# A two-layer recurrent kernel: helper items taken slot by slot on ScalarE and VectorE, not two slots at a time

**Trace summary.** The page is one execution under the profiler, slowest core; times in us unless marked ns, Lnnn a source line. Parts: engine busy times, 40 slices in busy tenths (PEclk is TensorE's granted clock), DMA queues, the critical chain, the costliest instruction groups (busy, mean ns, idle before and its releaser), DMA issues.

```text
span 1281.8 us, 31138 instructions
## 1 busy us (share of the span) xinstructions
PE 1173.2 (92%) x11813; PEld 760.7 (59%) x11820; DVE 803.8 (63%) x2017; ACT 674.6 (53%) x1375; POOL 818.2 (64%) x1098
## 2 busy tenths in 40 slices
PE   4899688998885979999999999999999999999997
PEld 2344455568562646665766665666666576666665
DVE  3777347723556558668658757757866865865552
ACT  2533142335412436656656656665665665666665
POOL 1778200040503577887887888878878788788886
PEclk9999679998987989999999999999999999999998
DMA  8200200022101421030130112103103013012101
GB/s 332 84 1 1 74 1 1 1 66 74 43 1 43 97 71 24 21 84 10 43 76 18 43 44 51 43 19 75 40 6 84 11 43 77 17 43 50 29 2 34
DMA packets 74752, 60.09 MB, mean 47 GB/s; under 512 B 38950, under 2 KB 69162, under 8 KB 73516
## 3 DMA queue, kind: packets, MB, share of 16 engines
q1 hardware_dynamic: 73580, 56.02, 17.0%
q0 software_dynamic: 1024, 2.09, 0.6%
HBM read 19.70 MB, written 4.72 MB: 19 GB/s over the span
## 4 chain that ended last, share of the span: by engine, by line
PE 58%; POOL 4%; ACT 3%; DVE 2%; issue 1%; DMA 1%; SPq 1%; DVEq 0%; POOLq 0%
PE S L1711 8%; PE S L1712 8%; PE S L1713 8%; PE A L1701 8%; PE O L1725 5%; PE O L1723 5%; PE O L1726 5%; PE M L1692 2%; POOL plow L1446 2%; PE M L1669 2%; PE M L1671 2%; PE M L1670 2%; PE M L1684 1%; ACT prob L1921 1%; ACT otok L1935 1%
## 5 line engine op out<-in xcount | busy, mean ns | idle before, releaser
L1446 POOL TENSOR_TENSOR plow<-prob 128x512 f16<-128x512 f32 (+3 forms) x640 | 582.6, 923 | 132.1 <-ACT prob L1921 110.3
L1921 ACT ACTIVATE prob<-S,keep_sigma 128x512 f32<-128x512 f32 (+3 forms) x640 | 383.2, 625 | 295.4 <-PE S L1713 295.3
L2021 DVE CUSTOM_DVE_ANT_0 junk<-A,mask_rows,part 128x512 bf16<-128x512 f32 (+3 forms) x384 | 249.9, 651 | 122.5 <-PE A L1701 86.5
L1723 PE MATMUL O<-V,prob 128*128 128x65 f16 x2176 | 234.1, 193 | 8.0 <-POOL plow L1446 8.0
L1725 PE MATMUL O<-V,prob 128*128 128x64 f16 x2176 | 233.8, 195 | 0.0
L1726 PE MATMUL O<-V,plow 128*128 128x65 f16 x2176 | 232.9, 192 | 0.0
L1711 PE MATMUL S<-rows 97*128 97x512 f16 (+3 forms) x640 | 223.4, 349 | 3.0 <-ACT prob L1921 2.4
L1723 PEld LDWEIGHTS O<-V,prob 128*128 128x128 bf16 x2176 | 203.5, 97 | 34.7 <-issue 6.4
L1712 PE MATMUL S<-rows 96*128 96x512 f16 (+3 forms) x640 | 222.8, 348 | 0.0
L1713 PE MATMUL S<-rows 96*128 96x512 f16 (+3 forms) x640 | 218.5, 346 | 0.0
L1725 PEld LDWEIGHTS O<-V,prob 128*128 128x128 bf16 x2176 | 202.6, 97 | 19.8 <-issue 0.3
(11 more groups left out here) (342 smaller groups left out, 1866.5 us busy)
## 6 DMA issues: line engine op xcount, KB each, us to landing
rows<-stage_rows SPq DMA_DIRECT2D x64, 256.0 KB, 3.3
V<-stage_v SPq DMA_DIRECT2D x16, 516.0 KB, 4.5
W<-in_W SPq DMA_DIRECT2D x2, 2048.0 KB
shifted<-turned SPq DMA_DIRECT2D x32, 128.0 KB, 2.2
rows<-stage_pos SPq DMA_DIRECT2D x64, 64.0 KB, 2.9
w<-in_w SPq DMA_DIRECT2D x2, 1024.0 KB
xe_rows<-zero SPq DMA_DIRECT2D x1, 1280.0 KB, 9.3
ye_rows<-xe SPq DMA_DIRECT2D x5, 256.0 KB, 3.0
```

The source lines that it names most:

```text
L1446: pool.tensor_tensor(plow[:, k % PB, 0:w], full, full.bitcast(BF16).rearrange("p (q e) -> p q e", e=2)[:, :, 1], ALU.subtract).then_inc(s_ ...
L1723: pe.matmul(both, high[:, cs, 1], vh[h][:, j, 0:HS + 1], start=(j == 0 and s == 0), stop=False, skip_group_check=True)
L1921: act.activation(prob[:, k % PB, 0:w], S[k % 2][:, 0:w], ACT.Exp, scale=sigma[:, 2 * p + h:2 * p + h + 1]).then_inc(s_exp, 1)
L2021: dve.tensor_tensor_reduce(junk[:, g % 2, 0:w], A[g % 2][:, 0:w], add, -1.0, before, ALU.add, ALU.min, out).then_inc(s_max, 1)
```

**Old kernel.**

- median of 3 runs (lowest, highest): 1285.36 us (1283.69, 1289.85)
- profiled execution: its own time, its span: 1283.69 us, 1281.8 us
- TensorE matmul busy: 1173.2 us, 92% of the span
- VectorE, ScalarE, GpSimd busy: 803.8, 674.6, 818.2 us
- mean granted TensorE clock: 0.96
- chain that ended last, by engine: PE 58%, POOL 4%, ACT 3%, DVE 2%
- one pass in the middle (from one v item to the same one a pass later: 615.99 to 719.25): 103.26 us

**Task.**

```python
q, k, v = jnp.einsum('bsx,xAnh->Abnsh', input, w)
q = q + q_bias[:, None, :]
a = jnp.einsum('bnqh,bnkh->bnqk', q, k) * h ** (-0.5)
emb = jnp.einsum('sf,fnh->nsh', sins, positional * FREQS ** (-0.5))
pos_scores = jnp.einsum('bnqh,nvh->bnqv', q, emb) * h ** (-0.5)
a = a + relative_causal(pos_scores)
mask = jnp.tril(jnp.ones((s, s), dtype=bool))
a = jax.nn.softmax(jnp.where(mask, a, NEG_INF), axis=-1)
o = jnp.einsum('bnqk,bnkh->bqnh', a, v).reshape(b, s, n * h)
out = o @ (out_kernel * (fan_in * fan_out) ** (-0.25)) + out_bias
...
x = x + s * g
```

**Patch.** In the slot loops of ScalarE and VectorE the items of slots n and n+1 were both taken after the exp (or row maximum) of slot n+1. Now the items of slot n are taken right after the exp (or row maximum) of slot n. TensorE, GpSimd and the DMA queue keep their programs.

```diff
@@ ScalarE
                 if n < ALL:
                     exps(*divmod(n, SLOTS))
                     p, at = divmod(n, SLOTS)
-                    if at % 2:
-                        for (kind, rel, c, tok) in plan[p == PAIRS - 1][at - 1] + plan[p == PAIRS - 1][at]:
-                            item(kind, rel, c, tok, p, 0)
+                    for (kind, rel, c, tok) in plan[p == PAIRS - 1][at]:
+                        item(kind, rel, c, tok, p, 0)
@@ VectorE
                     if not (last and rel == 2):
                         row_max(rel % 2, a, PRO_A + at, p, 2 * p + rel)
                     high = high if at else 0
-                    if at % 2:
-                        for (kind, rel, c, tok) in plan[last][at - 1] + plan[last][at]:
-                            item(kind, rel, c, tok, p, high)
-                            high += kind in ("q", "k", "v")
+                    for (kind, rel, c, tok) in plan[last][at]:
+                        item(kind, rel, c, tok, p, high)
+                        high += kind in ("q", "k", "v")
```

**Outcome.** The edit cost 1.1% of the run time.

The changed kernel takes 1302.37 us (median of 4 runs, 1301.57 to 1306.77) against 1287.61 us of the kernel before beside it (4 runs): ratio 1.0113, 95% interval 1.0085 to 1.0142. It is slower by 14.8 us. The profiled executions have spans of 1299.4 and 1281.8 us, 17.6 us apart. The mean granted TensorE clock is 0.961 after and 0.96 before.

The account below looks back on a forecast made before the run. The prediction took TensorE to bound the attention loop. Waits of 1.6 and about 0.2 us made 1.8 us a pass, times seven passes 12.6 us, so 1285.4 + 12.6 = 1298 us, range 1286 to 1314.

Parts of the forecast that it names:

- the sum: Attention loop: 1.6 us at slots 18 and 30 plus about 0.2 elsewhere, 1.8 us a pass, times seven passes, 12.6 us.
- TensorE bounds the loop: Attention loop, 600 to 800 us: TensorE is busy 197.20 of 200.00 us, so the question is whether the new order makes it wait.
- Small losses of about 0.15 us at slot 26: Most even slots with a ScalarE item: from S(n+3) waiting about 0.15 us to some tenths of slack; about 0.2 us a pass.
- 0.8 us at slots 18 and 30: Item and four otok copies stand between the exps, so exp(31) ends at 708.2 against 707.40: 0.8 us, twice a pass.
- Nothing won or lost on VectorE: VectorE in the attention loop: nothing is won there or on GpSimd, as both have idle time; 0 us in the forecast.
- The strongest way to the other side: Item bank and staged rows released earlier: half of TensorE's 2.8 us idle in 200 goes, about 1279 us; faster 0.08.

**Why the prediction was right, and where its steps missed.**

The prediction said 1298 us, 1286 to 1314, slower with a chance of 0.66. Measured were 1302.37 us, 14.8 us over the kernel before, where the sum said 12.6.

In what follows S(n) is the score tile of slot n, exp(n) its exponentials on ScalarE, A(n) the slot's tile of coarse scores whose row maxima VectorE takes, and an item a helper tile that TensorE makes, whose high half ScalarE takes and whose low half VectorE takes. A pass is the 80 slots of one pair of heads.

**The main cause.** An item of slot n on ScalarE is now in front of exp(n+1), but TensorE makes that item only after S(n+1) and A(n). So ScalarE, an in-order engine, idles 0.5 to 1.1 us ahead of an early item with the next scores ready (0.2 to 0.5 us ahead of an item before). Then exp(n+1) ends late, and S(n+3), which reuses its bank, finds TensorE waiting. Two runs show it. With ScalarE's half of the change alone the kernel was 1.0086 times as long, of the 1.0113 of the whole, and the weight loads of S waited 49.2 us for exps (48.7 with both halves, 15.9 before). With the full change and TensorE making S, A and items slot by slot, these waits were 1.4 us and the kernel took 0.9941 times the kernel before. The same order of TensorE with the items taken late as before gave 1.0035, so it is not a gain that merely hides the loss: the early items lose where TensorE's order is another, and gain where it is the same.

The Trainium skill, PSUM — Partial Sum Buffer, section "Engine vs sequencer instructions", says that the queues of ScalarE, VectorE and GpSimd are strict first-in first-out. The trace agrees: exp(27) began at 706.99, when the item ahead of it was served, though the last matmul of S(27) had begun at 705.21 and that of the item at 706.08.

**TensorE bounds the loop, so a wait there counts in full.** Right: between 600 and 800 us it was busy 197.20 us of 200 before and 194.59 after, both at a granted clock of 1.00.

**Small losses of about 0.15 us at slot 26, 0.2 us a pass in all.** Too small. Slot 26 lost 0.36 us; with 0.13 at slot 42 and 0.09 at slot 62 the small ones make 0.58 us a pass. The forecast took the start of exp(28), 701.21, as the time when S(29) was due. TensorE had begun S(29) 0.20 us sooner, and S(33), the other tile of the forecast, at 707.20 and not 707.40, as two rows of the kernel before show:

```profile
701.01 0.38 PE L1711 MATMUL S<-rows 97*128 97x512 f16 x1
707.20 0.38 PE L1711 MATMUL S<-rows 97*128 97x512 f16 x1
```

**0.8 us at slots 18 and 30, where four copies to otok, the attention's output, follow the item.** The size was near, 0.65 us each, but partly by luck, since two errors offset each other. At slot 30 S(33) was due 2.76 us after the start of exp(30) and not 2.96. And exp(31) ended 3.35 us after that start and not 3.74: the item was ready after 1.36 us instead of 1.52, and ScalarE's operations in a row each began 0.11 to 0.14 us before the one ahead had ended. The reading that the copies are what makes these slots dear missed in part. With ScalarE alone early and these two items put back behind the next exp, the kernel stayed at 1.01: the copies then waited 0.65 us for VectorE's reciprocals, and the weight load of A(34) 0.43 us for a row maximum. At slots 30 to 33 the loss fell to 0.15 us, and 1.02 us were lost at slots 34 to 37 instead. The two losses are not terms that can be removed by themselves.

**Nothing won or lost on VectorE, which has idle time.** This step failed. Idle time on average did not help, since VectorE's item waits for ScalarE's high half and the next row maximum stands behind it. Between slots 48 and 52 that cost 0.66 us a pass: the item waited 0.69 us, the row maximum began 1.99 instead of 0.89 us after the one before it, and A(51) waited 0.77 us on TensorE. With VectorE's half alone it was much worse, 1.0256, as ScalarE's high half then comes later still, and as two of VectorE's operations ahead of the reciprocals took 1.56 us longer. ScalarE's half alone lost 1.92 us a pass; with the 0.66 us this makes 2.58, where the full change lost 2.59.

**The sum.** It had 1.8 us a pass, where 2.59 were measured: 1.30 instead of 1.6 at slots 18 and 30, 0.58 instead of 0.2 for the small ones, 0.66 instead of nothing on VectorE, and 0.05 in small steps. That 12.6 came as near to 14.8 as it did is partly luck. The 14.8 is taken against four runs of the kernel before with a median of 1287.61 us; against the median of ten other runs of it, 1285.54 us, it would be 16.8 us, which is what the seven passes of the profiled executions show too.

**The strongest way to the other side, through item banks that come free sooner.** It exists but not in this kernel's order: there the weight loads of items waited only 2.4 us for VectorE's low half of q before. It pays where TensorE goes slot by slot. With late items those loads waited 18.9 us there, and with early items the list of waits names none, while the waits of S for exps were 1.4 us in both. So the 0.94% that early items win under that order of TensorE comes through the item bank and not through the exps.

What stays open: how the loss of VectorE's half alone divides between the order and the operations that took longer.

**What to carry to other kernels.**

When several in-order engines share a schedule, compare a job's place in the consumer's program with its place in the producer's. Here, moving it ahead in the consumers alone put their urgent work (here exp and row maximum) behind an input that was not there yet, and cost 1.1%. Moving it in all three engines at once gained 0.6%; ScalarE alone, VectorE alone, both of them, and TensorE alone each lost.

Before adding up losses slot by slot, look which second wait lies just under each one. Here reciprocals that were 0.03 us ahead of their reader came 0.65 us late once the order around them had changed.

To find when a tile is due, take the producer's own start from its timeline, and not the start of its reader: here they lay 0.20 us apart, more than the 0.15 us wait that was forecast.

**What the hardware showed that was not expected.**

Some of VectorE's work between SBUF tiles changed its duration from one pass to another and from kernel to kernel. The same cast of 64x512 float32 to float16 took from 407 to 1286 ns in the kernel before (rows of two lines of the kernel: minimum, median, maximum):

```profile
L1999 DVE CAST stage_pos<-shifted x28: 407/408/1286, 475.1 to 1122.9; 64x512 f16<-64x512 f32 x28
L2002 DVE TENSOR_TENSOR stage_pos<-shifted,stage_pos x28: 671/866/1378, 478.2 to 1124.7; 64x512 f16<-64x512 f32 x28
```

Of these 28 casts, 26 lay for less than a quarter of their time beside a GpSimd operation and took 407 to 410 ns; the two that lay wholly beside one took 1272 and 1286. The row maxima of 128x512 that go by TENSOR_REDUCE, which read PSUM, took 673 to 694 ns in all 192 cases, 133 of which lay wholly beside GpSimd's work.

With ScalarE alone early and slots 18 and 30 late, the median of that cast was 710 ns. Two operations between SBUF tiles ahead of the reciprocals took 1.17 and 0.93 us there (0.67 and 0.68 in the kernel before), while GpSimd's pair of differences under them took 2.49 us (2.16 before). For VectorE that is 0.75 us more, enough to make the reciprocals late. The Trainium skill, SBUF — State Buffer, section "SBUF: two separate sides", says that a GpSimd operation and a VectorE operation in a two-port mode, or one with two SBUF inputs against a GpSimd operation that reads SBUF, exclude each other on a shared port pair, which the one that starts first holds for its whole instruction. The stretched durations on both engines fit that, and so do the steady row maxima; no run here varied GpSimd's work alone, so the cause is argued, not shown.
